# Halving the step of the last quarter of the second edge walk in a two-layer graph kernel

## The chip, the cores and the metric

The kernel runs on one core of a Trainium2 chip. The metric is the device time of one execution in microseconds (us). Five engines work side by side: PE (TensorE, matmuls), DVE (VectorE), ACT (ScalarE), POOL (GpSimd) and SP (SyncE, here only semaphores and stores). Each runs its own list of instructions in order; they meet only at semaphores.

## The reference

What is computed, cut to what matters (`x` is 6250 nodes by 256; there are 106,250 edges, sorted by `dst`, each also present in the other direction, and one self loop for each node):

```python
# layer 0: gather, sum by dst, GRU cell, layer norm
msg = h[edge_src] + relvectors[edge_rel]
red = jax.ops.segment_sum(msg, edge_dst, num_segments=h.shape[0])
x = _layernorm(x + _gru_cell(red, h, w_ih, w_hh, b_ih, b_hh))
# layer 1: normalised sum over neighbours, then layer norm
deg_rsqrt = jax.lax.rsqrt(deg)
vals = deg_rsqrt[src] * deg_rsqrt[dst]
h = x @ W.T
out = jax.ops.segment_sum(vals[:, None] * h[dst], src, num_segments=N)
x = _layernorm(x + out)
```

The kernel brings the product with `W` behind the sum: it sums rows of the scaled `x` first, and multiplies each tile of 128 finished nodes by `W.T` afterwards.

## The kernel before

**Tiles.** Nodes stand in NT = 49 tiles of 128. Edges stand in 832 columns of 128. For the second layer the columns form CH = 4 chunks of G = 208, and inside each chunk the edges are sorted by the node that they are summed into, self loops last. So every chunk touches all 49 node tiles, from the first to the last.

**The gather.** POOL issues one indirect DMA for each column (`second_layer`, L611), which brings 128 rows of `gdram` into `rows`. H1 = 4 columns are a group, NG1 = 52 groups a chunk; the last three groups of a chunk hold loops only and aren't fetched. Eight groups (RING1) fit in the ring. SP passes on two messages: a group has landed (`arrived`, semaphore s_grp, L469), and a group's last step is done, so that its place is free (`released`, L488).

**The walk.** One step j is one pair of a node tile and a group that has edges for it. As each next step moves on by one node tile or by one group, NG1 + NT - 1 = J1 = 100 steps are enough for any data, and the program has exactly these; tables (`steps1`, `node_p1`) made at run time say which tile and group a step takes. A step is: on DVE `node_hots` (L880), a comparison that makes four 128x128 one-hot matrices out of the edges' keys; on PE `walk_step` (L1766), four fp32 matmuls of 256 columns, which the trace shows as eight records; on DVE `evict` (L921), which adds the PSUM bank to the tile's sum. The hots of step j+3 are made before step j is evicted (U = 4 banks). Each DVE step reads one word of `steps_i` into a register (`word_of`, TENSOR_LOAD, L875) for a later step; the first three steps of every call of `walk_second` read two.

**The closing half of the last chunk.** After NG1 steps of a chunk, step NG1 + t - 1 is the last that can touch tile t, whatever the data are. From there the last chunk finishes one tile a step. PE's list in round t is: the step NG1 + t, `second(t - 1)` (four records, L1982, the product with `W`), `turn_sums(t)` (two transposes, L1973), which waits for the evict of step NG1 + t - 1. ACT copies the transposed tile (L1660), `second` needs the copy. DVE's list in one round is: `whole` (L1198, wants `second`), `node_hots`, `spread` (L1205, statistics), the evict, `moments` (L1211), and for every fourth tile three small `collect` operations (L1216 to L1218). After the tiles 16, 32 and 44 (ROOTS) DVE works out inverse roots for the tiles so far (`final_roots`, twelve small operations that wait for each other, L951 to L1225). ACT then normalises them.

**The plan.** `plan_columns`, `plan_nodes`, `plan_groups` and `plan_releases` work out the tables on DVE and PE, in between the steps PLAN = 52 to 58 of the first layer's walk (about 410 to 466 us). In the first layer, POOL gathers for a walk of its own (L590), and between the layers the same ring is handed over.

## Time and profile before

| | us |
|---|---|
| median of 3 runs (lowest to highest) | 2152.46 (2150.89 to 2154.28) |
| the profiled execution, its own time | 2152.58 |
| span of that execution in the profile | 2150.8 |
| POOL busy | 1555.6 (72%) |
| PE busy | 1916.1 (89%) |
| DVE busy | 1716.6 (80%) |
| TensorE's granted clock, mean | 0.976 of full |

A span is the time from the first to the last instruction in the trace; 1.8 us of the execution's own time lie around it. In the timeline a row is: start, duration, engine, line, operation, what it writes and reads, count of records, and in brackets how long the engine sat idle before it and what ended that. The time that an instruction holds its engine is the distance to the next start, a little under the duration shown, as instructions overlap at their ends. A matmul's end is modelled, so PE is read by its starts too.

### The profile page before, as it was taken

The page shows a single profiled execution, that of the slowest core. Times are in us where ns is not written, and L with a number is a line of the kernel's source. Part 1 is how long each engine was busy: PE and PEld are TensorE (multiplying, and loading weights), DVE is VectorE, ACT ScalarE, POOL GpSimd, SP SyncE. Part 2 cuts the span into 40 slices and gives each one's busy share as a digit, 9 for nine tenths or more (in the row PEclk, how much of TensorE's full clock was granted, in tenths as well). Part 3 has the DMA queues.
Part 4 walks back from the last instruction along what each step waited for, and adds up shares of the span by engine and source line. Part 5 has one row for each costly group of instructions (what it writes and reads, how often), then busy time and mean ns, then how long its engine had stood idle before and what let it go on. Part 6 is the DMA issues. An engine that isn't in the chain of part 4 may idle for free. (4 is left out here: it accounts for less than half of the span.)

```text
span 2150.8 us, 41934 instructions
## 1 busy us (share of the span) xinstructions
PE 1916.1 (89%) x9408; PEld 1469.2 (68%) x9408; DVE 1716.6 (80%) x3028; ACT 909.5 (42%) x3071; POOL 1555.6 (72%) x1634
## 2 busy tenths in 40 slices
PE   3789988799999999999997999999989989877997
PEld 2567666467777776777775778776667767765886
DVE  7399998899999968888886889788767887544676
ACT  1100000136666634444442998487735777000123
POOL 5777777777777777677666777777777777777771
PEclk8899999899999999999999999999999999999999
DMA  5355555444444445666654333333333333333334
GB/s 139 111 158 170 178 169 169 124 136 143 142 143 143 142 151 174 185 190 186 193 174 133 101 106 107 102 106 106 106 106 106 105 106 106 106 106 106 106 106 140
DMA packets 125266, 289.62 MB, mean 135 GB/s; under 512 B 30198, under 2 KB 60342, under 8 KB 124876
## 3 DMA queue, kind: packets, MB, share of 16 engines
q0 software_dynamic: 77504, 211.67, 34.5%
q10 hardware_dynamic: 37088, 64.87, 8.7%
q1 hardware_dynamic: 10444, 10.38, 1.6%
q8 instruction: 99, 1.62, 0.3%
q14 instruction: 131, 1.07, 0.2%
HBM read 254.80 MB, written 38.40 MB: 136 GB/s over the span
## 5 line engine op out<-in xcount | busy, mean ns | idle before, releaser
L1766 PE MATMUL ps<-rows,onehot 128*128 x5632 | 1338.3, 391 | 118.3 <-SPq L469 57.5
L1766 PEld LDWEIGHTS ps<-rows,onehot 128*128 128x128 f32 x5632 | 1061.8, 192 | 330.2 <-issue 161.3
L590 POOL DMA_INDIRECT rows<-in_x_dram,tidx x831 | 801.1, 964 | 288.7 <-issue 239.7
L611 POOL DMA_INDIRECT rows<-gdram,tidx x784 | 744.7, 950 | 260.9 <-issue 240.5
L921 DVE TENSOR_TENSOR sums<-sums,ps 128x256 f32 x390 | 163.3, 419 | 240.5 <-PE ps L1766 218.7
L880 DVE SCALAR_TENSOR_TENSOR onehot<-tkey,node_p,ps 128x512 f32<-128x512 f32 x400 | 296.3, 741 | 14.5 <-issue 10.6
L938 DVE TENSOR_TENSOR sums<-ps,sums 128x800 f16<-128x800 f32 (+1 forms) x156 | 215.5, 1415 | 1.2 <-issue 1.2
L828 DVE SCALAR_TENSOR_TENSOR onehot<-tkey,node_p,ps 128x1024 f32<-128x1024 f32 x152 | 193.3, 1272 | 2.8 <-DVE steps_i L807 1.0
L1526 ACT ACTIVATE wT<-wT,a 128x208 f16<-128x208 f16 x312 | 116.1, 454 | 125.0 <-DVE wT L822 125.0
L1471 ACT COPY sums<-ps 128x256 f32<-128x256 f32 x49 | 18.3, 373 | 346.2 <-PE ps L1822 346.2
L1487 ACT ACTIVATE sums<-sums 128x50 f32<-128x50 f32 x416 | 94.9, 230 | 105.6 <-DVE sums L1002 105.6
L1660 ACT COPY rows<-ps 128x256 f32<-128x256 f32 x49 | 18.3, 372 | 276.7 <-PE ps L1973 276.7
L1526 ACT ACTIVATE onehot<-bias,a 128x208 f16<-128x208 f16 x312 | 116.1, 454 | 44.3 <-DVE bias L822 44.2
L1526 ACT ACTIVATE wT<-wT,b 128x208 f16<-128x208 f16 x312 | 115.6, 452 | 0.0
L1526 ACT ACTIVATE onehot<-bias,b 128x208 f16<-128x208 f16 x312 | 115.6, 452 | 0.0
L857 DVE TENSOR_TENSOR sums<-sums,ps 128x272 f32 x152 | 65.9, 433 | 58.5 <-PE ps L1766 54.4
L1830 PE MATMUL ps<-wT,sums 128*128 128x512 f32 x196 | 100.6, 638 | 0.0
L1962 PE MATMUL ps<-wT,sums 128*128 128x512 f32 x196 | 95.5, 611 | 4.6 <-DVE sums L1142 2.7
L1487 ACT ACTIVATION_READ_ACCUMULATOR sums<-sums 128x1 f32 x416 | 77.7, 187 | 0.0
L822 DVE TENSOR_TENSOR wT<-ps,n 128x1664 f16<-128x1664 f32 x39 | 73.3, 1881 | 0.0
L822 DVE TENSOR_TENSOR bias<-ps,n 128x1664 f16<-128x1664 f32 x39 | 73.3, 1881 | 0.0
L1920 PE MATMUL ps<-onehot,rows 128*128 128x416 f16 x312 | 61.9, 342 | 5.9 <-ACT onehot L1526 5.9
(308 smaller groups left out, 2017.0 us busy)
## 6 DMA issues: line engine op xcount, KB each, us to landing
xpd<-sums ACTq DMA_DIRECT2D x48, 384.0 KB, 3.2
sums<-xpd ACTq DMA_DIRECT2D x48, 384.0 KB, 3.6
rows<-in_x_dram,tidx POOLq DMA_INDIRECT x831, 2.8
rows<-gdram,tidx POOLq DMA_INDIRECT x784, 2.7
xt<-in_x_dram ACTq DMA_DIRECT2D x80, 128.0 KB, 3.0
gdram<-in_x_dram ACTq DMA_DIRECT2D x5, 1250.0 KB
gdram<-sums ACTq DMA_DIRECT2D x48, 128.0 KB
out_dram<-sums SPq DMA_DIRECT2D x5, 896.0 KB
```

The source lines that it names most:

```text
L590: pool.indirect_dma_start(rows[0:z, slot * RS:slot * RS + D], None, x[:, :], bass.IndirectOffsetOnAxis(ap=tidx[0:z, column:column + 1], ax ...
L611: pool.indirect_dma_start(rows[:, slot * D:slot * D + D], None, gdram[:, :], bass.IndirectOffsetOnAxis(ap=tidx[:, column:column + 1], axis ...
L822: return V.tensor_tensor(out_ap, ps[:, 6, 0:width].rearrange("p (a v) -> p a v", a=1).to_broadcast([P, count, width]), keys.rearrange("p ( ...
L828: V.scalar_tensor_tensor(onehot[:, h], tkey[:, bass.ds(tiles, H)].rearrange("p (k a) -> p k a", a=1).to_broadcast([P, H, P]), node_p[:, ba ...
L880: V.scalar_tensor_tensor(onehot[:, j % U, 0:H1, :], tkey[:, bass.ds(tiles, H1)].rearrange("p (k a) -> p k a", a=1).to_broadcast([P, H1, P] ...
L921: V.tensor_tensor(dest, dest, ps[:, BANKS1[j % U], 0:D], ALU.add).then_inc(s_acc[1], 1)
L938: return V.tensor_tensor(out_ap.rearrange("p (g i) v -> p g i v", g=CH), ps[:, 6, 0:width].rearrange("p (g i v) -> p g i v", g=1, i=1).to_ ...
L1487: A.activation(dump[:, q, :], prod[:, 1, q * B:(q + 1) * B], ACT.Identity, accum_out=pos[:, bass.ds(r * (SUB // CH) + column, 1)]).then_in ...
L1526: A.activation(slot[2][k][:, w * G:(w + 1) * G], slot[1][:, k, :], ACT.Identity, scale=numbers[:, bass.ds(at * PB + k, 1)]).then_inc(s_pv, 1)
L1766: prod = M.matmul(ps[:, h, 0:width], onehot[:, u % U, k, :], rows[:, bass.ds(at + k * stride, width)], start=(k == 0), stop=(k == q - 1))
L1830: M.matmul(ps[:, 3, :], xT[:, c * P:c * P + P], wT[:, 1, c, 0:2 * D], start=(c == 0), stop=(c == 1))
L1962: M.matmul(ps[:, 3, :], redT[:, c * P:c * P + P], wT[:, 0, c, 0:2 * D], start=(c == 0), stop=(c == 1))
```

## The change

The last chunk's steps take two columns, not four. Its 52 groups become 104 half groups (HALVES), so it needs 104 + 48 = 152 steps (J2), and the four chunks have 452 steps in place of 400 (ALL). What POOL fetches, the ring, the semaphore for each group of four columns and the first three chunks stay as they are. A step of the last chunk makes two one-hot matrices and issues two matmuls (four records); it waits for the whole group in which its half lies. Its closing half begins after 104 steps, in place of 52, and has 48 steps as before.

The planning works on two units: the floors are taken apart for the first three chunks and the last, and the last chunk's table of groups has a line of its own. Two calls of `walk_second` on DVE at the start of the last chunk become one.

```diff
+H2 = 2
+HALVES = NG1 * H1 // H2
+J2 = HALVES + NT - 1
+STEPS = (J1,) * (CH - 1) + (J2,)
+AT = tuple(J1 * g for g in range(CH))
+ALL = AT[-1] + J2
+AHEAD = H1 // H2 * (CH - 1) * NG1
...
             def node_hots(j, word):
-                tiles = ((word & (D - 1)) * H1).with_bounds(min_val=0, max_val=C - H1)
+                h, first = (H1, 0) if j < AT[-1] else (H2, AT[-1] // J1 * G)
+                tiles = ((word & (D - 1)) * h + first).with_bounds(min_val=first, max_val=C - h)
                 V.scalar_tensor_tensor(
-                    onehot[:, j % U, 0:H1, :],
+                    onehot[:, j % U, 0:h, :],
...
             def plan_columns():
-                floor_of(g0, st1, H1 * P)
                 step(V.tensor_scalar(cum, e1, 1.0, None, ALU.subtract))
-                floor_of(g1, cum, H1 * P)
+                for part, unit in ((slice(0, CH - 1), H1 * P), (slice(CH - 1, CH), H2 * P)):
+                    floor_of(g0[:, part, :], st1[:, part, :], unit)
+                    floor_of(g1[:, part, :], cum[:, part, :], unit)
...
             def plan_groups():
-                for g in range(CH):
-                    part = slice(g * J1, (g + 1) * J1)
+                for g in range(CH - 1):
+                    part = slice(AT[g], AT[g] + J1)
...
+                part = slice(AT[-1], ALL)
+                step(V.tensor_tensor(grp1[:, part], ps[:, 7, part], iota[:, 0:J2], ALU.add))
+                step(V.tensor_scalar(grp1[:, part], grp1[:, part], float(HALVES - 1), None, ALU.min))
+                step(V.tensor_scalar(past1[0:NG1, part], grp1[0:NG1, part], float(H2) / H1, -0.5, ALU.mult, ALU.add))
+                step(V.tensor_scalar(past1[0:NG1, part], past1[0:NG1, part], iota_p[0:NG1, 0:1], None, ALU.is_le))
...
             for g in range(CH):
-                at = g * J1
+                at = AT[g]
                 if g == CH - 1:
-                    walk_second(at, at + NG1)
-                    walk_second(at + NG1, at + NG1 + 2)
+                    at += HALVES
+                    walk_second(AT[g], at + 2)
                     for a, z in zip((0,) + ROOTS, ROOTS):
-                        walk_second(at + NG1 + 2 + a, at + NG1 + 2 + z, done=a)
+                        walk_second(at + 2 + a, at + 2 + z, done=a)
                         final_roots(a, z)
...
+            def walk_half(j):
+                half = pe.value_load(steps1[0:1, bass.ds(j, 1), 0], min_val=AHEAD + H1 // H2,
+                                     max_val=AHEAD + H1 // H2 + HALVES - 1)
+                at = ((half - H1 // H2) & (H1 // H2 * RING1 - 1)) * (H2 * D)
+                pe.wait_ge(s_acc[1], j + 1)
+                pe.wait_ge(s_oh[1], j + 1)
+                pe.wait_ge(s_grp[1], half >> 1)
+                for k in range(H2):
+                    prod = M.matmul(ps[:, BANKS1[j % U], 0:D], onehot[:, j % U, k, :],
+                                    rows[:, bass.ds(at + k * D, D)], start=(k == 0), stop=(k == H2 - 1))
+                prod.then_inc(s_mm[1], 1)
...
             def turn_sums(t):
-                pe.wait_ge(s_acc[1], (CH - 1) * J1 + NG1 + t + U)
+                pe.wait_ge(s_acc[1], AT[-1] + HALVES + t + U)
...
                 if g == CH - 1:
-                    walk_second(at, at + NG1, NG1)
+                    for j in range(at, at + HALVES):
+                        walk_half(j)
                     pe.wait_ge(s_ext, CH)
                     for t in range(NT - 1):
-                        walk_step(1, D, at + NG1 + t, t % U)
+                        walk_half(at + HALVES + t)
```

Two places show what the engines' lists become. On PE, one round of the closing half, from a transpose to the next (L1973 or L2006 the transposes, L1766 or L1798 the step, L1982 or L2015 the product with `W`). Before:

```order
L1973 MATMUL ps<-ident,sums 128x128
L1759 TENSOR_LOAD steps_i
L1759 ISA x2
L1766 REGISTER_ALU [waits s_grp1,s_oh1,s_acc1]
L1766 REGISTER_ALU
L1766 ISA
L1766 MATMUL ps<-rows,onehot 128x256
L1766 ISA
L1766 MATMUL ps<-rows,onehot 128x256
L1766 ISA
L1766 MATMUL ps<-rows,onehot 128x256
L1766 ISA
```

and after:

```order
L2006 MATMUL ps<-ident,sums 128x128
L1791 TENSOR_LOAD steps_i
L1791 ISA x2
L1796 REGISTER_ALU [waits s_oh1,s_acc1]
L1798 REGISTER_ALU [waits s_grp1]
L1798 REGISTER_ALU
L1798 ISA
L1798 MATMUL ps<-rows,onehot 128x256
L1798 ISA
L1798 MATMUL ps<-rows,onehot 128x256
L2015 MATMUL ps<-w1T,rows 128x256 [waits s_ycT]
```

Four matmuls and the product behind them become two and the product; the load of a table word and the register operations ahead of them stay, with one more.

On DVE, one round of the closing half (L1198 or L1217 is `whole`, L1205 or L1224 `spread`, L921 or L930 the evict, L1211 or L1230 `moments`). Before:

```order
L1198 SCALAR_TENSOR_TENSOR sums<-ps,deg_rs,sums 128x256 [waits s_h]
L880 REGISTER_ALU
L880 ISA
L880 SCALAR_TENSOR_TENSOR onehot<-tkey,node_p,ps 128x512
L1205 BN_STATS rows<-sums 128x6 [waits s_whole]
L875 TENSOR_LOAD steps_i
L875 ISA x2
L921 REGISTER_ALU [waits s_acc1,s_mm1]
L921 ISA
L921 TENSOR_TENSOR sums<-sums,ps 128x256
L1211 BN_AGGR rows<-rows 128x2 [waits s_v]
```

and after:

```order
L1217 SCALAR_TENSOR_TENSOR sums<-ps,deg_rs,sums 128x256 [waits s_h]
L889 REGISTER_ALU
L889 ISA
L889 SCALAR_TENSOR_TENSOR onehot<-tkey,node_p,ps 128x256
L1224 BN_STATS rows<-sums 128x6 [waits s_whole]
L883 TENSOR_LOAD steps_i
L883 ISA x2
L930 REGISTER_ALU [waits s_acc1,s_mm1]
L930 ISA
L930 TENSOR_TENSOR sums<-sums,ps 128x256
L1230 BN_AGGR rows<-rows 128x2 [waits s_v]
```

Only the width of the one-hot comparison has changed, 512 to 256 elements; everything else of the round is there as before.

## Rows read from the trace of the kernel before

**Rows 1.** Stretches: PE, PEld, DVE, ACT, POOL busy us (records); PEclk, DMA share, GB/s.

```profile
1885.00:1997.00 112.00, 82.98 (x358) 65.81 (x356) 48.63 (x91) 0.00 (x0) 84.62 (x90) 1.00 0.36 106
1997.00:2053.00 56.00, 55.10 (x272) 47.77 (x273) 38.81 (x112) 7.08 (x19) 42.51 (x45) 1.00 0.36 106
```

**Rows 2.** The last chunk's gather as one stretch, POOL alone.

```profile
1860.00:2107.00 247.00, 186.07 (x197) 1.00 0.36 105
```

**Rows 3.** Timeline, POOL: two of its waits, the second its last long one.

```profile
444.87 1.27 POOL L590 DMA_INDIRECT rows<-in_x_dram,tidx  x1 [4.30 <-SPq L488]
...
1369.32 0.95 POOL L611 DMA_INDIRECT rows<-gdram,tidx  x1 [2.76 <-DVEq L1135]
```

**Rows 4.** Timeline, PE, where the closing half of the last chunk opens.

```profile
1992.85 3.72 PE L1766 MATMUL ps<-rows,onehot 128*128 x16 [1.35 <-DVE onehot L880]
1997.90 1.99 PE L1766 MATMUL ps<-rows,onehot 128*128 x8 [1.33 <-SPq L469]
...
2001.67 1.03 PE L1982 MATMUL ps<-w1T,rows 128*128 128x256 f32 x4
```

**Rows 5.** Timeline, DVE: `whole` of tile 0, and of tile 44.

```profile
2002.74 0.48 DVE L1198 SCALAR_TENSOR_TENSOR sums<-ps,deg_rs,sums 128x256 f32<-128x256 f32 x1 [0.27 <-PE ps L1982]
...
2133.65 0.48 DVE L1198 SCALAR_TENSOR_TENSOR sums<-ps,deg_rs,sums 128x256 f32<-128x256 f32 x1 [0.77 <-PE ps L1982]
```

**Rows 6.** Timeline, PE: one full round of the closing half.

```profile
2045.36 1.89 PE L1766 MATMUL ps<-rows,onehot 128*128 x8
2047.09 1.03 PE L1982 MATMUL ps<-w1T,rows 128*128 128x256 f32 x4
2047.95 0.38 PE L1973 MATMUL ps<-ident,sums 128*128 128x128 f32 x2
2048.17 1.89 PE L1766 MATMUL ps<-rows,onehot 128*128 x8
```

**Rows 7.** Timeline, DVE: the same round.

```profile
2045.35 0.48 DVE L1198 SCALAR_TENSOR_TENSOR sums<-ps,deg_rs,sums 128x256 f32<-128x256 f32 x1 [0.17 <-PE ps L1982]
2045.75 0.74 DVE L880 SCALAR_TENSOR_TENSOR onehot<-tkey,node_p,ps 128x512 f32<-128x512 f32 x1
2046.40 0.42 DVE L1205 BATCH_NORM_STATS2 rows<-sums 128x6 f32<-128x256 f32 x1
2047.47 0.42 DVE L921 TENSOR_TENSOR sums<-sums,ps 128x256 f32 x1 [0.65 <-PE ps L1766]
```

**Rows 8.** Timeline, DVE, behind the first roots: `whole` and evict of later rounds.

```profile
2051.63 0.48 DVE L1198 SCALAR_TENSOR_TENSOR sums<-ps,deg_rs,sums 128x256 f32<-128x256 f32 x1 [0.77 <-PE ps L1982]
...
2054.22 0.45 DVE L1198 SCALAR_TENSOR_TENSOR sums<-ps,deg_rs,sums 128x256 f32<-128x256 f32 x1
...
2056.34 0.42 DVE L921 TENSOR_TENSOR sums<-sums,ps 128x256 f32 x1 [0.68 <-issue]
...
2056.77 0.45 DVE L1198 SCALAR_TENSOR_TENSOR sums<-ps,deg_rs,sums 128x256 f32<-128x256 f32 x1
...
2059.32 0.45 DVE L1198 SCALAR_TENSOR_TENSOR sums<-ps,deg_rs,sums 128x256 f32<-128x256 f32 x1
...
2060.82 0.42 DVE L921 TENSOR_TENSOR sums<-sums,ps 128x256 f32 x1
...
2061.59 0.48 DVE L1198 SCALAR_TENSOR_TENSOR sums<-ps,deg_rs,sums 128x256 f32<-128x256 f32 x1
...
2063.53 0.42 DVE L921 TENSOR_TENSOR sums<-sums,ps 128x256 f32 x1 [0.47 <-issue]
```

**Rows 9.** Timeline, PE, in the round that waits for DVE after those roots.

```profile
2054.26 0.44 PE L1973 MATMUL ps<-ident,sums 128*128 128x128 f32 x2 [0.52 <-DVE sums L921]
2055.35 1.99 PE L1766 MATMUL ps<-rows,onehot 128*128 x8 [0.65 <-DVE onehot L880]
```

**Rows 10.** Timeline, DVE: two operations of `plan_columns` that follow each other.

```profile
410.22 0.26 DVE L651 TENSOR_SCALAR sums<-sums 128x200 f32<-128x200 f32 x1
410.51 0.27 DVE L652 TENSOR_SCALAR sums<-sums 128x200 f32<-128x200 f32 x1
```

More of the change, by code:

```diff
@@ L98 @@
 assert BEGUN % U == 2 and BEGUN + 2 <= OWN_A and BEGUN + (3 * THIRDS + 2) * U < J1
+assert H1 == 2 * H2 and ALL <= 512 and HALVES <= 256 and AT[-1] % U == 0 and ALL % U == 0 and AHEAD % (2 * RING1) == RING1
 assert C * P >= E and C % (S * H) == 0 and RND % U == 0 and SUB % CH == 0 and NG1 % S1 == 0 and CH * NG1 % RING1 == 0 and RING1 * H1 <= S * H and RING1 * D * H1 <= S * H * RS and G % PB == 0
@@ L227, in build @@
         planned = again(begin_b, begin_b + SUB * P // 2)
-        node_t1 = planned(CH * J1)
-        grp1 = planned(CH * J1)
+        node_t1 = planned(ALL)
+        grp1 = planned(ALL)
         def perm_set(hots, buckets):
@@ L503, in _ @@
             first_groups(1, RING1, H1)
-            groups(1, free1_i, CH * NG1, RING1, H1, CH * J1)
+            groups(1, free1_i, CH * NG1, RING1, H1, ALL)
             def put(t, tiles, rws):
@@ L911, in walk_second @@
                             spread(i * body + (done + u), u % U)
-                        if u < body - 1 and j + U < CH * J1:
+                        if u < body - 1 and j + U < ALL:
                             words[u + U] = word_of(j + U)
@@ L1073, in plan_groups @@
                     step(V.tensor_scalar(grp1[:, part], grp1[:, part], float(g * NG1 + NG1 - 1), None, ALU.min))
-                    step(V.tensor_scalar(past1[0:NG1, g, :], grp1[0:NG1, part], iota_p[0:NG1, g:g + 1], None, ALU.is_le))
-                step(V.reduce_sum(upto1[0:NG1, :], past1[0:NG1], axis=AX_X))
+                    step(V.tensor_scalar(past1[0:NG1, part], grp1[0:NG1, part], iota_p[0:NG1, g:g + 1], None, ALU.is_le))
+                part = slice(AT[-1], ALL)
[3 more added lines that the diff above has]
+                step(V.tensor_scalar(past1[0:NG1, part], past1[0:NG1, part], iota_p[0:NG1, 0:1], None, ALU.is_le))
+                step(V.reduce_sum(upto1[0:NG1, 0:CH - 1],
+                                  past1[0:NG1, 0:AT[-1]].rearrange("p (g j) -> p g j", j=J1), axis=AX_X))
+                step(V.reduce_sum(upto1[0:NG1, CH - 1:CH], past1[0:NG1, part], axis=AX_X))
                 dve.sem_inc(s_upto, 1)
-                note(V.tensor_scalar(steps1[:, 0:CH * J1, 0], grp1[32:33, :], 1.0, None, ALU.add))
-                note(V.scalar_tensor_tensor(steps1[:, 0:CH * J1, 1], node_t1[32:33, :], float(D), grp1[32:33, :],
+                note(V.tensor_scalar(steps1[:, 0:AT[-1], 0], grp1[32:33, 0:AT[-1]], 1.0, None, ALU.add))
+                note(V.tensor_scalar(steps1[:, part, 0], grp1[32:33, part], float(AHEAD + H1 // H2), None, ALU.add))
+                note(V.scalar_tensor_tensor(steps1[:, 0:ALL, 1], node_t1[32:33, :], float(D), grp1[32:33, :],
                                             ALU.mult, ALU.add))
@@ L1400, in _ @@
             for g in range(CH):
-                at = g * J1
+                at = AT[g]
                 if g == CH - 1:
-                    walk_second(at, at + NG1)
-                    walk_second(at + NG1, at + NG1 + 2)
+                    at += HALVES
+                    walk_second(AT[g], at + 2)
                     for a, z in zip((0,) + ROOTS, ROOTS):
-                        walk_second(at + NG1 + 2 + a, at + NG1 + 2 + z, done=a)
+                        walk_second(at + 2 + a, at + 2 + z, done=a)
                         final_roots(a, z)
-                    walk_second(at + NG1 + 2 + ROOTS[-1], at + J1, done=ROOTS[-1])
+                    walk_second(at + 2 + ROOTS[-1], ALL, done=ROOTS[-1])
                     break
@@ L1846, in plan_nodes @@
                 pe.wait_ge(s_past, 2)
-                M.matmul(ps[:, 7, 0:CH * J1], ones[0:NT, :], past1[0:NT].rearrange("p g j -> p (g j)"),
+                M.matmul(ps[:, 7, 0:ALL], ones[0:NT, :], past1[0:NT, :],
                          start=True, stop=True).then_inc(s_plan_mm, 1)
@@ L1853, in plan_groups @@
                 for g in range(CH):
-                    last = M.matmul(ps[:, 7, g * J1:(g + 1) * J1], colrep1[0:NT, g, :], past1[0:NT, g, :],
+                    part = slice(AT[g], AT[g] + STEPS[g])
+                    last = M.matmul(ps[:, 7, part], colrep1[0:NT, g, :], past1[0:NT, part],
                                     start=True, stop=True)
```

25 lines of the change are left out of this document (13 added, 12 removed).

## The prediction

> **What bounds the kernel now.** First read the stretches. In the first half of the last chunk PE is busy for 82.98 of 112 us, in the closing half for 55.10 of 56 [rows 1]. So the halves have different limits. In the first half it is the gather: POOL issues 197 DMAs in 247 us, 1.254 us for a column and 5.01 for a group of four, without a gap worth naming [rows 2], and PE does the two steps of a group in 3.72 us, then waits for the next group, 1.33 us the last time [rows 4]. POOL's last long wait lies at 1369 us [rows 3]; from there it only counts columns, and nothing in the last chunk's walk can make it faster. In the closing half it is PE: a round is 1.73 for the step (2045.36 to 2047.09), 0.86 for the product, 0.22 for the transposes, 2.81 in all, with no gap [rows 6]. DVE waits 0.65 us in that round [rows 7]. It comes to the front only where the inverse roots are worked out: from the evict at 2047.47 [rows 7] to the next `whole` at 2051.63 [rows 8] are 4.16 us, and PE is then late by 1.56 us (2048.17 to 2055.35 [rows 6, 9] less two rounds of 2.81).
>
> **What the change saves.** Two matmuls less in a step are half of 1.73, 0.865 us. In the first 52 steps (now 104) that is worth nothing, as PE waits there for the gather. In the closing half it is 48 x 0.865 = 41.5 us if nothing else is late.
>
> **What it costs: the closing half opens later.** A closing step may only start when as many steps have gone as there are groups, now half groups. Which edges these are follows from the inputs (count the edges of the last chunk that aren't loops by source tile, 24,819 of them, and divide by 512 or 256). Before, step 52 is node tile 26 with group 26, and step 53, behind which the first product stands, is tile 27 with group 26. After, step 104 is tile 35 with half group 69 and step 105 is tile 35 with half group 70, in group 35. In other words, the opening stood where the gather had brought 27 groups of 49, and will stand where it has brought 36. The clock agrees: the chunk's gather starts at 1860, its 108th column is issued at 1860 + 108 x 1.254 = 1995.4, and PE takes the group at 1997.90 [rows 2, 4]. Nine groups later is 9 x 5.01 = 45.1 us: PE takes step 105 at 2043.0. Its step lasts 0.865, so the product starts at 2043.9, and `whole` of tile 0 follows 1.07 us behind it (2001.67 to 2002.74 [rows 4, 5]), at 2044.95. Before, it stood at 2002.74: 42.2 us later. This alone uses up the 41.5 us. After step 105 three steps of PE fit easily into the 5.01 us of a group, so the gather is no limit any more; its last group lands at about 2108.
>
> **Who is late in the closing half then.** PE would need 0.865 + 0.86 + 0.22 = 1.95 us for a round. DVE's round must be counted. From `whole` the next start is 0.40 later, from the hots 0.65 [rows 7]. The halved hots are an operation of the same kind and width as `whole`, so 0.40 too, 0.25 less. From `whole` to evict took 1.50 us in the one round where nothing was waited for (2059.32 to 2060.82), so the work itself is 1.25 after the change. But DVE also reads a table word between `spread` and evict, the evict's address comes out of a register, and `spread` is handed over only when `whole` is done; the hots' width doesn't enter there. In the first three rounds behind a root two words are read, and `whole` to evict takes 2.12 us (2054.22 to 2056.34) with 0.68 of idle time that nobody is named for; with one word it took 1.50 or less, so that a word costs at least 0.62 [rows 8]. For one word I have two ends: 1.25, if the read hides behind the work, and 1.94 (2061.59 to 2063.53 [rows 8]), seen once. I take 1.50, nearest to the clean round. From evict to `whole` are 0.43 (2056.34 to 2056.77) and 0.77 in a round with `collect` (2060.82 to 2061.59). So DVE's usual round is 1.93, as long as PE's, and each special round has no cover left.
>
> The Trainium skill ("DMA: Bandwidth & Descriptors", section on latency and other measured facts) puts a floor of some 600 ns under a register load; by its figure, as an estimate, one word less than the two-word round gives 1.52 us, and the sum below would be 1 us more.
>
> **The sum, from `whole` of tile 0 to `whole` of tile 44 on DVE**: 44 rounds of 1.93 = 84.9; 11 `collect` of 0.34 = 3.7; nine rounds with two words, 0.62 more each = 5.6; three sets of roots, 4.16 - 0.43 - 0.34 = 3.39 each = 10.2. Together 104.4 us, against PE's 44 x 1.95 = 85.8. Before it was 2133.65 - 2002.74 = 130.9 [rows 5]. `whole` of tile 44 then stands at 2044.95 + 104.4 = 2149.35, 15.7 us later than before. What follows it (five tiles, the last roots, the last output, 17.15 us up to the span's end of 2150.8) is DVE's and ACT's and keeps its length.
>
> **The plan.** Two floors are now made in two parts: three 150-wide and three 50-wide operations for each in place of three 200-wide ones. A 200-wide one takes 0.30 us (410.22 to 410.51 [rows 10]); 50 elements less save 0.05 by the slope of the hots, so a floor costs 3 x (0.25 + 0.21) in place of 0.90, 0.5 more, 1.0 for two. In `plan_groups` there are three more operations, and wider ones, 0.8. That is 1.8 us on DVE at 410 to 452 us. DVE is the late engine there: POOL is stopped for 4.30 us at 444.87, waiting for a group's release, and once more at 1369.32 by DVE's extraction of a chunk [rows 3]. So it goes through to the gather's end and to everything behind it. Bounds: nothing, if hidden; 4.5 us, if each of nine operations took 0.5. PE's longer plan matmuls (452 columns, not 400) are under 0.1.
>
> Other edits have one answer. One call of `walk_second` less at the opening saves a register read that DVE waited for under the gather: nothing. PE's one more register operation lies behind the matmuls in the queue; in the round where PE had run dry, a step began 1.09 us after the transposes (2054.26 to 2055.35 [rows 9]), and the product and the transposes in between cover 1.08: nothing, or up to 0.1 us a round where DVE isn't the late one. The first half has three steps in 5.01 us of gather, at no more than some 1.2 us each on PE: hidden. The ring: group 48 needs the place of group 40, which by the rounds below is free well before it is wanted (some 15 us).
>
> **Forecast**: 15.7 + 1.8 = 17.5 us on the profiled execution's 2152.58 (its median of three is 2152.46): 2170 us.
>
> **Rivals.**
> (a) The reads hide, PE is the bound: DVE's round is 1.25 + 0.43 = 1.68, below 1.95. A set of roots costs PE 1.56 before; one step of the cover is 0.865 shorter, so 2.4, twice; the third hits `whole` of tile 44 directly with 4.15 (130.9 - 44 x 2.81 - 2 x 1.56). 85.8 + 4.8 + 4.15 = 94.8, `whole` of tile 44 at 2139.7, with the plan 7.9 us later: 2160.5. For it: the clean round. Against it: the 0.68 us that DVE sat idle in six of the rounds behind the first two sets. The Trainium skill ("Advanced Engine Details and Errata", section on the sequencer loop) says that while a control instruction runs, other engine instructions are read and queued. By that rule it would go this way, to 2160.5; the 0.68 us speak against it, as here the evict's own address hangs on the register.
> (b) A one-word round takes the 1.94 seen once: 35 rounds of 0.44 more, 15.4 us: 2185.
> (c) No change: reads hidden, the first two sets of roots covered, the plan hidden: 2044.95 + 85.8 + 4.15 = 2134.9, 1.25 later than before, and the tail shorter by the 0.865 of a last step: 2153. It needs three favours at once.
> (d) Faster: the closing half opens on an earlier group than I counted, because the plan packs the edges otherwise than my count. Each group is worth 5.01 us; from four groups (group 31) on the forecast is no slower than before, from five on it is faster, 2145. For it: no row names a group. Against it: the start at 1997.90 fits group 26 [rows 4]; one group more or less would be 5 us off.
> (e) The step doesn't get shorter. The order of the instructions rules this out: two matmuls, a 256-wide comparison.
>
> **How the numbers follow.** The forecast with its spread of the word's price (1.4 to 1.8 us) is 2163 to 2181, chance 0.62; (a) 0.16; (b) 0.12; (c) 0.07; (d) 0.03. The range is 2157 to 2183: it takes in (a), whose lower side has the plan hidden, and leaves out the far end of (b), (c) and (d). A measurement can tell about 0.2%, 4.3 us, from no change. Slower by more: forecast, (a), (b), 0.90; within: 0.07; faster: 0.03.
>
> **What would show it.** The first product of the closing half near 2044 to 2046 us (right about the opening); rounds of 1.9 to 2.0 us, 2.5 with two words; DVE idle ahead of the evict by "issue", no longer by PE; PE waiting for DVE in the closing half; POOL's last DMA 1 to 2 us later than before. It would be wrong if PE has no gaps in the closing half (then (a)), or if PE starts it before 2030 us.

## The result, and the profile after

| us | before | after |
|---|---|---|
| median | 2153.17 (4 runs, 2150.89 to 2154.28) | 2172.98 (4 runs, 2172.34 to 2174.62) |
| the profiled execution, its own time | 2152.58 | 2172.56 |
| its span | 2150.8 | 2170.3 |
| `whole` of tile 0 | 2002.74 | 2044.84 |
| `whole` of tile 44 | 2133.65 | 2153.13 |
| between the two | 130.91 | 108.29 |
| from there to the span's end | 17.15 | 17.17 |

The changed kernel takes 1.0095 times as long (95% interval 1.0083 to 1.0107), 20 us more; 2170.0 was forecast, 2157 to 2183 the range. In the profiled executions the closing half of the last chunk opens 42.1 us later and is 22.6 us shorter, which leaves the 19.5 us that the span has grown.

PE's timeline where the closing half opens, in the changed kernel (L1798 is a step of two columns, L2006 the transposes, L2015 the product with `W`), to be held against [rows 4]:

```profile
2038.49 1.13 PE L1798 MATMUL ps<-rows,onehot 128*128 x4 [1.97 <-SPq L477]
2039.86 1.13 PE L1798 MATMUL ps<-rows,onehot 128*128 x4 [0.23 <-issue]
2041.20 1.13 PE L1798 MATMUL ps<-rows,onehot 128*128 x4 [0.21 <-issue]
...
2042.81 1.13 PE L1798 MATMUL ps<-rows,onehot 128*128 x4 [0.27 <-issue]
2043.77 1.03 PE L2015 MATMUL ps<-w1T,rows 128*128 128x256 f32 x4
2044.64 0.38 PE L2006 MATMUL ps<-ident,sums 128*128 128x128 f32 x2
2044.85 1.03 PE L1798 MATMUL ps<-rows,onehot 128*128 x4
2045.72 1.03 PE L2015 MATMUL ps<-w1T,rows 128*128 128x256 f32 x4
```

At 2038.49 PE still waits 1.97 us for the gather. The first product starts at 2043.77, where it started at 2001.67 [rows 4]. The last three rows are a round as short as PE can make it: 1.95 (the step's 0.87, the product's 0.86, the transposes' 0.21), where it was 2.81 [rows 6]. PE doesn't stay at it, as DVE's timeline of the same half shows (L1217 is `whole`, L1224 `spread`, L930 the evict), to be held against [rows 7, 8]:

```profile
2044.84 0.48 DVE L1217 SCALAR_TENSOR_TENSOR sums<-ps,deg_rs,sums 128x256 f32<-128x256 f32 x1 [0.27 <-PE ps L2015]
...
2047.42 0.45 DVE L1217 SCALAR_TENSOR_TENSOR sums<-ps,deg_rs,sums 128x256 f32<-128x256 f32 x1
...
2049.54 0.42 DVE L930 TENSOR_TENSOR sums<-sums,ps 128x256 f32 x1 [0.95 <-issue]
...
2049.97 0.45 DVE L1217 SCALAR_TENSOR_TENSOR sums<-ps,deg_rs,sums 128x256 f32<-128x256 f32 x1
...
2056.75 0.45 DVE L1217 SCALAR_TENSOR_TENSOR sums<-ps,deg_rs,sums 128x256 f32<-128x256 f32 x1
...
2057.51 0.42 DVE L1224 BATCH_NORM_STATS2 rows<-sums 128x6 f32<-128x256 f32 x1
2058.25 0.42 DVE L930 TENSOR_TENSOR sums<-sums,ps 128x256 f32 x1 [0.32 <-issue]
...
2058.68 0.45 DVE L1217 SCALAR_TENSOR_TENSOR sums<-ps,deg_rs,sums 128x256 f32<-128x256 f32 x1
...
2077.10 0.45 DVE L1217 SCALAR_TENSOR_TENSOR sums<-ps,deg_rs,sums 128x256 f32<-128x256 f32 x1
...
2078.19 0.40 DVE L930 TENSOR_TENSOR sums<-sums,ps 128x256 f32 x1
...
2153.13 0.48 DVE L1217 SCALAR_TENSOR_TENSOR sums<-ps,deg_rs,sums 128x256 f32<-128x256 f32 x1 [0.78 <-DVE rows L1244]
```

From `whole` to `whole` a round with two words takes 2.55 us (2047.42 to 2049.97), one with a single word 1.93 (2056.75 to 2058.68). Ahead of the evict DVE is idle for 0.95 and 0.32 us and no other engine is named. Before, it was idle there by PE [rows 7]. The last round of a call of `walk_second` reads no word at all, and there the evict follows `whole` by 1.09 us (2077.10 to 2078.19) without idle time, where it takes 1.50 with one word and 2.12 with two.

Two things in the closing half I hadn't seen coming. First, four rounds with one word were as long as if they had two. DVE's evicts and PE's steps, and two stretches with the DMA's share and GB/s as the last columns:

```profile
2109.28 0.42 DVE L930 TENSOR_TENSOR sums<-sums,ps 128x256 f32 x1 [0.32 <-issue]
2112.18 0.42 DVE L930 TENSOR_TENSOR sums<-sums,ps 128x256 f32 x1 [0.94 <-issue]
2114.76 0.42 DVE L930 TENSOR_TENSOR sums<-sums,ps 128x256 f32 x1 [0.98 <-issue]
...
2136.72 1.13 PE L1798 MATMUL ps<-rows,onehot 128*128 x4 [0.72 <-issue]
```

```profile
2110.00:2114.00 4.00, 3.61 (x18) 2.95 (x17) 2.85 (x10) 0.66 (x2) 0.00 (x0) 1.00 1.02 336
2134.00:2142.00 8.00, 6.79 (x33) 5.36 (x33) 5.78 (x21) 6.05 (x14) 0.00 (x0) 1.00 0.70 231
```

The late evicts (the other two are at 2136.50 and 2140.97) lie where the output is being stored. The reads of table words have records of their own, listed by source line: engine, count, shortest, median and longest duration in ns, first and last start in us. DVE's (L883) in 2054 to 2077 and in 2110 to 2115, and PE's (L1791) in 2110 to 2115:

```profile
L883 DVEq TENSOR_LOAD <-steps_i x11: 300/302/305, 2055.4 to 2075.8; - x11
L883 DVEq TENSOR_LOAD <-steps_i x2: 917/938/959, 2110.7 to 2113.2; - x2
L1791 PEldq TENSOR_LOAD <-steps_i x2: 954/957/960, 2110.5 to 2112.7; - x2
```

A read lasts 0.30 us, and 0.92 to 0.96 under the stores, on both engines. Second, PE behind the first roots, with the granted clock as the third column from the right in the stretch:

```profile
2083.15 1.10 PE L2015 MATMUL ps<-w1T,rows 128*128 128x256 f32 x4 [1.60 <-DVE sums L1217]
2085.15 0.69 PE L2006 MATMUL ps<-ident,sums 128*128 128x128 f32 x2 [0.90 <-DVE sums L930]
2086.34 2.07 PE L1798 MATMUL ps<-rows,onehot 128*128 x4 [0.50 <-DVE onehot L889]
2088.20 1.91 PE L2015 MATMUL ps<-w1T,rows 128*128 128x256 f32 x4
```

```profile
2086.00:2092.00 6.00, 5.66 (x14) 4.54 (x15) 3.49 (x11) 1.67 (x5) 4.48 (x6) 0.50 0.37 109
```

PE sat idle for 3.0 of the 4.8 us ahead of 2086.34, then ran at half its clock, 1.2 GHz: the step took 1.86 us, and DVE waited for PE:

```profile
2092.40 0.42 DVE L930 TENSOR_TENSOR sums<-sums,ps 128x256 f32 x1 [1.01 <-PE ps L1798]
```

Before, with gaps of 0.52 and 0.65 us there [rows 9], the clock stayed at 1.00.

POOL's timeline, to be held against [rows 3], and its last DMA:

```profile
447.27 1.26 POOL L598 DMA_INDIRECT rows<-in_x_dram,tidx  x1 [4.99 <-SPq L496]
...
1370.44 0.95 POOL L619 DMA_INDIRECT rows<-gdram,tidx  x1 [3.24 <-SPq L496]
...
2104.41 0.95 POOL L619 DMA_INDIRECT rows<-gdram,tidx  x1 [0.30 <-issue]
```

and the last DMA of the kernel before:

```profile
2104.89 0.95 POOL L611 DMA_INDIRECT rows<-gdram,tidx  x1 [0.30 <-issue]
```

POOL is 2.4 us late at 447 and 1.1 at 1370, and not late at the end.

### The profile page after: what moved, and what is told of

Same layout as the page of the kernel before. It is cut to its first block and busy times, and to the rows that moved or that the text cites. A ratio compares the mean times of both kernels' runs of the same rounds, so it can differ in the third digit from the quotient of the medians.

```text
span 2170.3 us, 42441 instructions
## 1 busy us (share of the span) xinstructions
PE 1903.4 (88%) x9216; PEld 1432.5 (66%) x9216; DVE 1729.2 (80%) x3141; ACT 909.0 (42%) x3071; POOL 1548.0 (71%) x1634
## 5 line engine op out<-in xcount | busy, mean ns | idle before, releaser
L1785 PE MATMUL ps<-rows,onehot 128*128 x4832 | 1149.0, 393 | 88.1 <-SPq L477 43.4
L1785 PEld LDWEIGHTS ps<-rows,onehot 128*128 128x128 f32 x4832 | 915.9, 193 | 269.9 <-issue 121.1
L930 DVE TENSOR_TENSOR sums<-sums,ps 128x256 f32 x442 | 184.8, 418 | 249.7 <-PE ps L1785 129.6
L889 DVE SCALAR_TENSOR_TENSOR onehot<-tkey,node_p,ps 128x512 f32<-128x512 f32 (+1 forms) x452 | 293.7, 650 | 14.6 <-issue 10.5
L1798 PE MATMUL ps<-rows,onehot 128*128 x608 | 173.7, 412 | 55.0 <-DVE onehot L889 28.5
L1798 PEld LDWEIGHTS ps<-rows,onehot 128*128 128x128 f32 x608 | 107.2, 196 | 108.1 <-issue 98.0
```

The lines of the kernel that those rows point to most:

```text
L889: V.scalar_tensor_tensor(onehot[:, j % U, 0:h, :], tkey[:, bass.ds(tiles, h)].rearrange("p (k a) -> p k a", a=1).to_broadcast([P, h, P]), ...
L930: V.tensor_tensor(dest, dest, ps[:, BANKS1[j % U], 0:D], ALU.add).then_inc(s_acc[1], 1)
L1785: prod = M.matmul(ps[:, h, 0:width], onehot[:, u % U, k, :], rows[:, bass.ds(at + k * stride, width)], start=(k == 0), stop=(k == q - 1))
L1798: prod = M.matmul(ps[:, BANKS1[j % U], 0:D], onehot[:, j % U, k, :], rows[:, bass.ds(at + k * D, D)], start=(k == 0), stop=(k == H2 - 1))
```

## The experiments

Eleven kernels ran. The time of the kernel before moved with the chip between 2151.2 and 2155.1 (medians of its runs beside each batch), and the gather's last DMA fell between 2101.4 and 2107.7 from one program to the next, so ratios are to the runs of before on the same chip, and the measure of the closing half is the time from `whole` of tile 0 to `whole` of tile 44. Each of the last two columns is read from one profiled execution.

| kernel | median, us | ratio to before, 95% | `whole` 0 | tile 0 to 44 |
|---|---|---|---|---|
| after | 2172.98 | 1.0095 (1.0083 to 1.0107) | 2044.84 | 108.29 |
| words carried | 2162.77 | 1.0055 (1.0034 to 1.0076) | 2042.40 | 100.38 |
| words carried, read moved | 2164.25 | 1.005 (1.003 to 1.007) | 2047.52 | 99.00 |
| one matmul a step | 2172.9 | 1.0095 (1.0075 to 1.0116) | 2048.67 | 106.41 |
| no reads | 2159.3 | 1.0028 (1.0017 to 1.004) | 2042.58 | 95.92 |
| before, reads moved | 2153.25 | 0.9993 (0.9984 to 1.0002) | 2003.59 | 129.11 |
| before, more plan | 2156.76 | 1.0006 (0.9997 to 1.0016) | 2003.56 | 130.83 |
| before, no gather | 2118.38 | 0.983 (0.9808 to 0.9852) | 1963.56 | 132.05 |
| after, no gather | 2139.43 | 0.9928 (0.991 to 0.9946) | 2012.71 | 107.99 |
| after, stores held | 2177.7 (one run) | | 2043.01 | 105.04 |
| after, PE kept busy | 2170.23 | 1.0087 (1.0067 to 1.0108) | 2042.05 | 106.42 |
| after, both | 2178.11 (one run) | | 2044.80 | 103.84 |

### Who is late in the closing half: the matmuls or the reads

**A lighter PE.** In the closing half's steps one matmul, not two:

```diff
-            def walk_half(j):
+            def walk_half(j, q=H2):
...
-                for k in range(H2):
+                for k in range(q):
...
-                        walk_half(at + HALVES + t)
+                        walk_half(at + HALVES + t, 1)
```

> The changed kernel with one matmul in place of two in each step of the closing half (the second column's sum is left out there). PE's round falls from 1.95 to 1.52 us. Theory 1 (DVE is the late engine): at most 2 us less than 2173, from the waits behind the roots. Theory 2 (PE is the late engine): 44 rounds of up to 0.43, some 15 us less, 2158.

PE's work in a round is 0.43 us less, and the closing half 1.9 us shorter, 1.4 of it in the rounds 19 to 27 behind the first roots, where PE had been late. DVE's rounds are the same ones:

```profile
2058.63 0.48 DVE L1217 SCALAR_TENSOR_TENSOR sums<-ps,deg_rs,sums 128x256 f32<-128x256 f32 x1
...
2060.15 0.42 DVE L930 TENSOR_TENSOR sums<-sums,ps 128x256 f32 x1 [0.32 <-issue]
...
2060.58 0.45 DVE L1217 SCALAR_TENSOR_TENSOR sums<-ps,deg_rs,sums 128x256 f32<-128x256 f32 x1
```

Again 1.93 to 1.95. So in the usual round DVE doesn't wait for PE's matmuls.

**No reads on DVE.** The comparison and the evict take fixed addresses:

```diff
-                        if u < body - 1 and j + U < ALL:
+                        if done is None and u < body - 1 and j + U < ALL:
                             words[u + U] = word_of(j + U)
...
-                        dest = sums1[:, bass.ds(at, D)]
+                        dest = sums1[:, bass.ds(at, D)] if done is None else sums1[:, NT * D:(NT + 1) * D]
```

> The changed kernel with no table read on DVE in the closing half: the comparison takes the last two columns always and the evict adds to a spare tile (the sums of the last steps are left out of the tiles). The operations, their sizes and waits stay. Theory 1: DVE's round is its work alone, 1.68 us, PE is the bound with 1.95: 2158 to 2161, near the run with the read moved. Theory 2: 2172 to 2174.

12.4 us go from the closing half, to 95.92, where rival (a) of the prediction had summed 94.8. Now DVE waits for PE's product, not ahead of the evict (`whole` is L1225 here, `spread` L1232, the evict L938):

```profile
2054.63 0.48 DVE L1225 SCALAR_TENSOR_TENSOR sums<-ps,deg_rs,sums 128x256 f32<-128x256 f32 x1 [0.35 <-PE ps L2023]
...
2055.42 0.42 DVE L1232 BATCH_NORM_STATS2 rows<-sums 128x6 f32<-128x256 f32 x1
2055.75 0.41 DVE L938 TENSOR_TENSOR sums<-sums,ps 128x256 f32<-128x256 f32 x1
...
2056.57 0.48 DVE L1225 SCALAR_TENSOR_TENSOR sums<-ps,deg_rs,sums 128x256 f32<-128x256 f32 x1 [0.32 <-PE ps L2023]
```

From `spread` to evict are 0.33 us, not 0.74; PE is the bound, at 1.94 to 2.12 us a round in the rounds 1 to 14. This is the state that the prediction's rival (a) needed, and it takes the reads away to get there.

Where the 12.4 us come from matters. The nine two-word rounds lose 7.6, the three with roots 2.4, the rounds 19 to 30 another 2.2. The rounds 3 to 14, with one word each and no roots near, take 24.1 us where they took 24.6: there PE stands right behind DVE, as its steps start 2.01 us apart on average even without a read on DVE (11 rounds from 2052.60 to 2074.70), and the one read costs the kernel next to nothing.

The Trainium skill ("Advanced Engine Details and Errata", section on the sequencer loop) says that other engine instructions are read and queued while a control instruction runs. Here that doesn't hide the read: behind it in DVE's list stand the register operations that work out the evict's address, and the evict starts only after them. The run takes away the read and the address from a register together, but the changed kernel parts them: the round at 2077.10 takes its address from a register and reads no word, and its evict comes at 1.09 us, against 1.12 in this run (2054.63 to 2055.75). So it is the read that costs DVE 0.4 us. In a one-word round the word read isn't even the evict's own, which was read four rounds earlier.

**Words kept across calls.** Each call of `walk_second` on DVE re-reads words that the call before had; here they are handed on, so that no round reads two:

```diff
-                    words = {U - 1: word_of(i * body + (first + U - 1))}
+                    words = {} if keep is None else keep
+                    if i * body + (first + U - 1) not in words:
+                        words[i * body + (first + U - 1)] = word_of(i * body + (first + U - 1))
...
-                        if u < body - 1 and j + U < ALL:
-                            words[u + U] = word_of(j + U)
+                        if j + U < ALL and (keep is not None or u < body - 1) and j + U not in words:
+                            words[j + U] = word_of(j + U)
```

> The changed kernel, but the table words that DVE has read in one segment of the closing half are kept for the next one, so no round reads two words; nothing else is moved. Theory 1 (in the closing half DVE is the late engine, and each read of a table word that stands between the statistics and the evict holds it up): nine rounds of 0.62 us go, 5.6 us less than the changed kernel's 2173.0, about 2167.4. Theory 2 (PE is the late engine, a DVE read is hidden): less than 1 us of change, 2172 to 2174.

The rounds behind the first roots are 1.96, 1.92 and 1.93, where after had 2.58, 2.56 and 2.55. That is the expected 5.6 us; the closing half lost 7.9. With the shorter waits behind the roots PE's clock stayed at 1.00 in 2082 to 2134, and the rounds 19 to 27, which PE had made late, are 1.4 us shorter; the other 0.9 are spread over the rounds with roots and those under the stores.

**The read behind `whole`.** On top of that, the read stands ahead of the comparison, not behind `spread`:

```diff
+                        if done is not None and j + U < ALL:
+                            words[j + U] = word_of(j + U)
                         if j + (U - 1) < ALL:
```

> The changed kernel with the words kept as in the run before and, in the closing half, the read moved from between the statistics and the evict to behind the product's add (ahead of the one-hot comparison), where DVE has 0.4 us and more of work queued. Theory 1: the read has cover, DVE's round falls from 1.93 to about 1.7, PE with 1.95 becomes the bound; the add of tile 44 comes near 2140 in place of 2153.1, time 2158 to 2162. It stays slower than the kernel before, since the opening is 42 us later. Theory 2: no change beyond 1 us. A third outcome, that a read costs the same wherever it stands: about 2167, as in the run before.

Missed: `whole` of tile 44 was expected near 2140, some 95 us behind tile 0, and comes 99.0 behind it; the time isn't told apart from the run without the move. Most of the miss has two places. In the usual rounds PE is the bound already, as without any read: in 2053 to 2077 it is busy all the time, and its steps start 2.01 us apart.

```profile
2053.00:2077.00 24.00, 24.00 (x121) 20.45 (x121) 20.34 (x70) 4.47 (x12) 18.21 (x20) 1.00 0.36 108
```

In the six rounds behind the first two sets of roots, where PE has a lead, the move saves little: they take 11.3 us, against 11.6 with the read unmoved and 9.6 with none. The read still costs DVE 0.3 us a round at its new place, where it shows in 2053 to 2077 as up to 0.33 us of unnamed idle time ahead of the comparison. The three rounds with roots take 16.0 us, against 14.0 with no reads.

### Whether the plan's extra work goes through

Three floors more in the plan of the kernel before (nine operations of 200 elements, some 2.7 us by [rows 10]):

```diff
+                for _ in range(3):
+                    floor_of(g0, st1, H1 * P)
                 floor_of(g0, st1, H1 * P)
```

> The kernel before with nine more operations of 0.30 us in the planning (one floor of 200 columns worked out four times in place of once, with the same result), 2.7 us of DVE at about 411 us. The predicted step (DVE is late there, and what it loses goes through to the gather's end): the last DMA and the time 2.7 us later, 0.13%. Rival (the later stages give it back, as the trace after shows, where POOL was 3.3 us late at 846 us, 1.1 at 1370 and not late at the end): less than 1 us at the end, though POOL is late at 846 us.

POOL's timeline:

```profile
846.38 0.94 POOL L590 DMA_INDIRECT rows<-in_x_dram,tidx  x1 [3.24 <-SPq L488]
...
1197.16 0.94 POOL L611 DMA_INDIRECT rows<-gdram,tidx  x1 [1.13 <-SPq L488]
...
2104.90 0.95 POOL L611 DMA_INDIRECT rows<-gdram,tidx  x1 [0.30 <-issue]
```

and the place of its second row in the kernel before:

```profile
1195.68 0.94 POOL L611 DMA_INDIRECT rows<-gdram,tidx  x1 [3.33 <-SPq L488]
```

At 846 POOL is 3.8 us later than in the kernel before (842.61). Up to the wait for a free place at 1195 to 1197 it is 3.7 us late, behind it 1.5, since it waits 1.13 us there in place of 3.33 (in the changed kernel 1.31). At 1371 it is 1.8 us late (1.1 in the changed kernel), and the last DMA is where it was (2104.90 and 2104.89). The ratio of 1.0006 can't tell: 2.7 us would be 1.0013, inside its interval. Nor is one last DMA enough, as it moves by 6 us between programs. But the eight profiles with the changed kernel's plan and gather put it at 2103.6 on average (2101.37 to 2107.66), against 2104.89 and 2105.40 in the two with the plan of the kernel before. The rival's claim for the start holds (POOL is late at 846), and so does its claim for the end as far as these rows tell: the delay isn't found there, and over half of it has gone where a later wait gets shorter. How the rest goes isn't shown.

### What the change is worth without the gather

In the kernel before, and in the changed one, the last chunk's gather is left out, so that PE isn't held up by it (its sums are then made of old rows; SP's wait for the groups is changed to match):

```diff
                             slot, column = grp % RING1 * H1 + k, grp * H1 + k
+                            if g == CH - 1:
+                                pool.sem_inc(s_tail[k], 16)
+                                continue
                             pool.indirect_dma_start(
```

> The kernel before without the last chunk's gather: POOL only signals that the rows are there (the last chunk's sums are made of old rows). Theory (the first half of that chunk is bound by the gather, at 2.5 us a step, PE alone needs 1.75): the opening comes as early as the walk allows. Chunk 2's walk ends near 1860 to 1865, then 52 steps of 1.75 us, so the closing half opens near 1955 in place of 1998 and the time falls by 40 us or a little more. The closing half itself stays at 130.9 us.

> The changed kernel without the last chunk's gather, as in the run before this one. If half the step cost half the time (0.865), 104 steps would take 90 us like the 52 of four columns, and the change would gain 23 us here (108.3 in place of 130.9 in the closing half). My theory: PE can't start a step of two columns more often than every 1.35 us (2038.49, 2039.86, 2041.20 in the trace after, with 0.2 us of idle time by issue), so the first half takes 104 x 1.35 = 140 us, 49 more than with four columns, and the changed kernel is slower than e7 by about 26 us, gather or no gather.

PE's timeline of the first half, first before, then after (L1803 is its step):

```profile
1860.22 100.41 PE L1771 MATMUL ps<-rows,onehot 128*128 x464 [1.21 <-SPq L471]
```

```profile
1999.69 1.12 PE L1803 MATMUL ps<-rows,onehot 128*128 x4 [0.17 <-issue]
2001.03 1.12 PE L1803 MATMUL ps<-rows,onehot 128*128 x4 [0.21 <-issue]
2002.31 1.12 PE L1803 MATMUL ps<-rows,onehot 128*128 x4 [0.16 <-issue]
```

With four columns the steps follow each other without a gap, 100.41 us for 58 of them (the last few of the chunk before among them), 1.73 each. With two columns a step starts every 1.31 us, though its matmuls take 0.87; the rest is idle time that no engine is named for. The 105 steps up to the opening took 139 us (1871.1 to 2010.1). So the opening is 49.2 us later than without the change and the closing half 24.1 us shorter, 25.1 us lost in the two profiled executions. The medians of two runs each are 21 apart (expected 26; the two runs of the kernel before differ by 7.7). So the change loses with the gather gone as well as with it. In the kernel before, taking the gather away was worth 36.7 us (a little over 40 expected); the first product came at 1962.50, where the opening had been put near 1955. It isn't the gather alone that makes small steps dear in the first half. DVE isn't late there: it waits for PE ahead of its evicts, 0.5 us in each.

### Where the last 3.9 us of the closing half went

The sum had 104.4 us from tile 0 to 44, the trace 108.29. Round by round (named by the tile of the `whole` that opens them), the rounds 28, 29, 37 and 39, under the stores, are 2.5 us too long, those from 19 to 27, in which PE came late behind the roots, 1.4. The rest (one round of 2.28, the two-word rounds, the roots) adds up to nothing. Two edits, each for one of the two, and both together.

**Stores held.** Until tile 44 is done no output is stored:

```diff
                 for a, tiles in PUTS:
-                    sp.wait_ge(s_o, a + tiles)
+                    sp.wait_ge(s_o, ROOTS[-1])
```

> The changed kernel with the first five output stores held until the sixth is due (tile 44), nothing else; it computes the same. In the changed kernel's closing half four one-word rounds of DVE (whole at 2110.04, 2112.61, 2134.39 and 2138.86) took 0.62 us more than the others, with 0.93 to 0.98 us of unnamed idle time ahead of the evict, and PE shows unnamed idle time at the same places (0.72 us at 2136.72). They are the stretches in which the stores run (325 to 347 GB/s in 2110 to 2114, 171 to 293 in 2134 to 2142). Theory (the stores slow the reads of table words): without stores in the closing half these four rounds are 1.93 like the others, and from whole of tile 0 to whole of tile 44 it takes 108.3 - 4 x 0.63 = 105.8 us. Rival (it is the place in the program, its code being loaded or its tables): the four rounds stay at 2.55 and the stretch at 108.3. The span gets longer by up to 12 us in either case, as 5.6 MB of stores at some 340 GB/s then stand behind tile 44, so the span decides nothing.

DVE's evicts at the places where after had 0.94 and 0.98 us of idle time (the tiles 28 and 29), with nothing being stored:

```profile
2108.51 0.42 DVE L930 TENSOR_TENSOR sums<-sums,ps 128x256 f32 x1 [0.32 <-issue]
...
2110.44 0.42 DVE L930 TENSOR_TENSOR sums<-sums,ps 128x256 f32 x1 [0.32 <-issue]
```

```profile
2106.00:2114.00 8.00, 8.00 (x41) 6.70 (x40) 6.78 (x23) 1.49 (x4) 0.00 (x0) 1.00 0.01 3
```

All four rounds are as short as the others (1.92 to 1.95 us, 2.26 for the one with `collect`), and DVE's reads between 2106 and 2114 last 0.30 us:

```profile
L883 DVEq TENSOR_LOAD <-steps_i x3: 301/302/303, 2107.6 to 2111.5; - x3
```

The place in the program is the same, so it isn't that. The closing half is 105.04, 0.8 less than expected: PE's clock fell behind the roots here too, but for a shorter while, and the rounds 19 to 27 are only 0.2 us too long, not 1.4:

```profile
2086.00:2092.00 6.00, 6.00 (x28) 4.99 (x27) 4.54 (x16) 3.59 (x8) 4.47 (x6) 0.86 0.35 102
```

The time itself is longer, as all stores now stand behind tile 44.

**PE kept busy.** Six matmuls more at each of the first two sets of roots:

```diff
+                    def filler(t, count):
+                        for _ in range(count):
+                            M.matmul(ps[:, BANKS1[(t + 1) % U], 0:D], ident[:, :], w1T[:, 0, :], start=True, stop=True)
+
                     for t in range(NT - 1):
+                        if t - 2 in ROOTS[:2]:
+                            filler(t, 1)
                         walk_half(at + HALVES + t)
+                        if t - 1 in ROOTS[:2]:
+                            filler(t, 3)
                         if t:
                             second(t - 1)
+                        if t - 1 in ROOTS[:2]:
+                            filler(t, 2)
                         turn_sums(t)
```

> The changed kernel with six more matmuls of 256 columns on PE behind each of the first two sets of roots, three ahead of the product that waits, two ahead of the transposes and one ahead of the next step; their sums go into a PSUM bank that the next step starts anew, so that nothing changes in what is computed. In the changed kernel PE sat idle there for 1.60, 0.90 and 0.50 of 5.0 us (from 2081.55 on), and then its granted clock was 0.50 in 2086 to 2092: the step took 1.86 us (2086.34 to 2088.20), not 0.96, and DVE waited 1.01 us for PE at 2092.40; behind the second roots 0.79 in 2126 to 2134. Theory (the lower clock is a part of the 3.9 us that the closing half took more than I had summed): with PE busy the clock stays at 1.00 there, the round from tile 19 on loses 0.69 and the trailing ones another 0.7, and from whole of tile 0 to tile 44 it takes 106.9 us, the time 2171.5. Rival (the rounds behind the roots are DVE's anyway, or the filling matmuls themselves hold the product up): 108.3 or more, with the clock at 1.00 and the time 2173.

They came to stand one round ahead of the waits that I meant, and so filled the time before the product of tile 17; what was left of the waits was 0.27 and 0.75. The stretch behind the roots:

```profile
2086.00:2092.00 6.00, 5.35 (x26) 4.48 (x27) 4.38 (x17) 4.95 (x12) 4.48 (x6) 1.00 0.35 107
```

The clock stayed at 1.00 (0.50 in after) and the rounds 19 to 27 are 1.92 to 1.95, or 2.27 with `collect`. The closing half is 106.42, for an expected 106.9.

**Both.**

> Both edits at once: stores held until tile 44, and PE kept busy behind the first two sets of roots. If the two are separate causes that add, from whole of tile 0 to whole of tile 44 it takes 108.3 - 2.5 - 1.4 = 104.4 us, which is what the prediction's sum gave. If they are one cause or neither is one, 105.8 or more.

103.84 us, half a microsecond under the prediction's sum, with the one-word rounds at 1.92 to 1.96 (but for one of 2.28 and one of 1.50), the eight with `collect` at 2.26 to 2.30 and the nine with two words at 2.55 to 2.65. So these two account for the gap between sum and trace.

### The search for a version that beats both

Both edits of the reads, in the kernel before:

```diff
+                        if done is not None and j + U < CH * J1:
+                            words[j + U] = word_of(j + U)
                         if j + (U - 1) < CH * J1:
-                            node_hots(j + (U - 1), words[u + U - 1])
+                            node_hots(j + (U - 1), words[j + U - 1])
```

> The kernel before (steps of four columns everywhere) with the two edits of the runs on DVE's reads: words kept across segments, the read of the closing half moved behind the product's add. Theory 1 (with four columns PE is the bound at 2.81 us a round, and DVE's reads only matter in the three to five rounds behind each set of roots): the stretch from the add of tile 0 to that of tile 44 falls from 130.9 to 128 to 130 us, the tail after it by up to 1.3 us (that much the tail lost in the two runs on the changed kernel); time 1 to 4 us below the kernel before, so 0.1 to 0.2%. Theory 2 (reads hold up every round here too): 10 us less.

The closing half is 129.11 us, 1.8 shorter, and the ratio 0.9993 (0.9984 to 1.0002): not told apart from no change. PE is late in that kernel's rounds, and DVE's reads have 0.65 us of cover. No kernel here that computes the result beats the kernel before by a margin that can be measured.

## Why the prediction held

**The opening: right.** First product forecast at 2043.9, measured 2043.77; `whole` of tile 0 at 2044.95, measured 2044.84. Counting which group the last chunk's step 105 needs, and multiplying nine groups by POOL's 5.01 us, gave the largest term. That it agrees within 0.1 us is luck: in the eight profiles with the same opening and gather `whole` of tile 0 lies between 2042.05 and 2048.67, at 2044.5 on average.

**The limit of the saving: right.** Nothing that the closing half could save was more than the opening cost: at most 48 x 0.865 = 41.5 us. Even without a single read on DVE the kernel is slower than before (1.0028).

**DVE's round: right.** 1.93 and 2.55 us, as summed. The 1.50 from `whole` to evict was a choice between 1.25 and 1.94, not worked out, and it was right; so was the reading of the 0.68 us of unnamed idle time as the price of a second word. The lower end was off: without a read it is 1.09 us, not 1.25. The Trainium skill ("DMA: Bandwidth & Descriptors", section on latency and other measured facts) has a floor of some 600 ns for such a load. The 0.62 us by which a second word lengthens the round are near it, but they are the load and the register operations around it; the load's own record is 0.30 us, half of that floor.

**The closing half: 3.9 us too short.** The term "44 rounds of 1.93" took every one-word round to be alike. Under the stores a read costs 0.63 us more (2.5 us for four rounds; shown by holding the stores, and by the reads' own records of 0.92 to 0.96 us for 0.30), and behind the roots, where the prediction had PE with time to spare, its idle time brought the clock down (1.4 us; shown by keeping it busy).

**The plan: wrong.** The step that failed is "so it goes through to the gather's end". POOL is late by it at 447 us and at 1370, but no longer at 2104. The added 2.7 us in the kernel before showed the same, and that a later wait for a free place takes up over half of it; the times themselves can't tell. I had taken two waits of POOL for a proof that every later time hangs on them. The size was off too: the six 150-wide operations took 0.30 us each and the six 50-wide 0.24, so the floors cost 1.4 us more, not 1.0, and POOL was 2.4 us late at 447, not 1.8.

**The tail: right**, 17.17 for 17.15 us. So 15.7 + 1.8 = 17.5 was the sum, and 15.7 + 3.9 = 19.6 us is what happened: an error of 3.9 us and one of 1.8 with opposite signs. The forecast of 2170.0 is nearer to 2172.6 than its steps deserve.

**A bound that was wrong and cost nothing**: two-column steps in the first half were to take "no more than some 1.2 us each". They take 1.31, three of them 3.93, still under the 5.01 us of a group.

**A bound that doesn't follow from its numbers**: 2163, the lower end of "2163 to 2181". With 1.4 us in place of 1.50 the 35 one-word rounds give 3.5 us back, which is 2166.5; the upper end, with 1.8, comes out at 2180.5 as stated.

## What to carry to other kernels

A smaller step helps the stage that is bound by its width and delays any stage that starts after a fixed number of steps; work out first at which piece of incoming data that start falls, before and after. When the matmuls of a round shrink, count the next engine's round with its register reads, not only its arithmetic. Here they brought DVE level with PE in the usual round, and put it behind PE wherever a round reads two words or follows the roots. A wait in an early stage is paid at the end only if no later wait can take it up, so look for later waits before passing a cost through.

## What the runs showed of the hardware beyond that

- PE starts a two-column step, for which it reads a table word and works out an address, no more often than every 1.31 us here, though the four records of the step take 0.87. With eight records, 1.73 us, this doesn't show. That the read and the register operations set the interval is argued from the unnamed idle time; no run takes them away on PE.
- The evict didn't start before a read that stands ahead of it in DVE's list was done, even where its address came from an earlier read: 1.09 us from `whole` without a read, 1.50 with one.
- A read of one table word lasts 0.30 us, and 0.92 to 0.96 while the output is stored (336 GB/s in 2110 to 2114), on DVE and on PE alike. PE shows up to 0.72 us of unnamed idle time ahead of a step there. By what path the stores reach the reads stays open.
- PE's granted clock was 0.50 (1.2 GHz, not 2.4) from 2086 to 2092, behind waits of 1.60, 0.90 and 0.50 us in a row. With those waits partly filled by matmuls it stayed at 1.00.
